# Order of the first loads, batch 0's split and the slot of the maxima in a two-layer attention kernel

### Which function is being tuned?

```python
# layer 0: 16 heads of 32; emb = cond[:, None, :]
scale, shift = split(emb @ W_emb + b_emb)
xn = rms_norm(x, g_norm) * (1 + scale) + shift
q, k, v = heads(xn @ W_qkv)
q, k = rms_norm(q, g_q), rms_norm(k, g_k)
o = softmax(q @ k.T * 32 ** -0.5) @ v
x = x + o + o @ W_out
# layer 1: one head of 16 (index 1), over the 512 channels as positions
xt = x.transpose(0, 2, 1)                      # cond is the mask
q, k, v = xt @ Wq[1], xt @ Wk[1], xt @ Wv[1]
scores = q @ k.T / 4 * mask_k + (1 - mask_k) * -1e30
head = (softmax(scores) * mask_q) @ v
x = x + (tile(head, 16) @ Wo).transpose(0, 2, 1)
```

### Which lines change?

The loads of W_out, W_o and layer 1's projections move from slot -46 to slot -30, behind the load of batch 1's tokens. Batch 0's normalised tokens are split into high and low parts by ScalarE and VectorE instead of GpSimd; the later batches stay on GpSimd. The splits of the four parts of W_qkv stand at slots -33, -31 and -29 on both engines. The maxima move from slot -8 to -7 and the shift from -4 to -3.

```diff
-MAX = (-8, 1, H)
-SHIFT = (-4, 4, NG)
+MAX = (-7, 1, H)
+SHIFT = (-3, 4, NG)
...
-MODULATION, FIRST_WEIGHTS, LAST_WEIGHTS = -33, -33, -30
+MODULATION, WEIGHTS = -33, {-33: (0,), -31: (1,), -29: (2, 3)}
...
                 sp.dma_start(gk_bc[:], g_k.partition_broadcast(P)).then_inc(s_gains, 16)
+
+            def load_late_weights():
                 sp.dma_start(w_out_in[:], W_out.rearrange("(c p) n -> p c n", p=P)).then_inc(s_wout, 16)
...
                 if s == FIRST:
                     load_weights()
+                if s == FIRST + H:
+                    load_late_weights()
...
                 for n, _k in due(s, *X_SPLIT):
-                    x_split(n)
+                    if n > 0:
+                        x_split(n)
...
+            def first_x_hi():
+                act.wait_ge(a_xnT, 4)
+                a.activation(xn_hi[:], xn_T[:], ACT.Copy).then_inc(s_xhi, 1)
...
             for s in range(FIRST, LAST):
-                if s == FIRST_WEIGHTS:
-                    weights_hi(0)
-                    weights_hi(1)
-                if s == LAST_WEIGHTS:
-                    weights_hi(2)
-                    weights_hi(3)
+                for c in WEIGHTS.get(s, ()):
+                    weights_hi(c)
...
                 for n, j in due(s, *X_T):
                     modulate(n, j)
+                if s == X_SPLIT[0]:
+                    first_x_hi()
...
+            def first_x_lo():
+                dve.wait_ge(s_xhi, 1)
+                v.tensor_tensor(xn_lo[:], xn_T[:], f32(xn_hi[:]), ALU.subtract).then_inc(s_xlo, 1)
...
                 if s == MODULATION:
                     all_modulations()
-                    for c in range(KC):
-                        weights_lo(c)
+                for c in WEIGHTS.get(s, ()):
+                    weights_lo(c)
+                if s == X_SPLIT[0]:
+                    first_x_lo()
```

More of the change, by code:

```diff
@@ L232, in build @@
         v_recip1 = sem("v_recip1")
-        g_xhi, g_xlo, g_kgain, g_nt, g_y, g_olo, g_xn, g_x, g_pad0, g_pad = map(
-            sem, ["g_xhi", "g_xlo", "g_kgain", "g_nt", "g_y", "g_olo", "g_xn", "g_x", "g_pad0", "g_pad"])
+        s_xhi, s_xlo = sem("s_xhi"), sem("s_xlo")
+        g_kgain, g_nt, g_y, g_olo, g_xn, g_x, g_pad0, g_pad = map(
+            sem, ["g_kgain", "g_nt", "g_y", "g_olo", "g_xn", "g_x", "g_pad0", "g_pad"])
         block = ctx.enter_context(nc.Block())
@@ L380, in x_split @@
                 wait(pool, p_qkv, at(n, 6, 0))
-                g_.tensor_scalar(xn_hi[:], xn_T[:], 1.0, 0.0, ALU.mult, ALU.add).then_inc(g_xhi, 1)
-                pool.wait_ge(g_xhi, at(n, 1, 1))
-                g_.tensor_tensor(xn_lo[:], xn_T[:], f32(xn_hi[:]), ALU.subtract).then_inc(g_xlo, 1)
+                g_.tensor_scalar(xn_hi[:], xn_T[:], 1.0, 0.0, ALU.mult, ALU.add).then_inc(s_xhi, 1)
+                pool.wait_ge(s_xhi, at(n, 1, 1))
+                g_.tensor_tensor(xn_lo[:], xn_T[:], f32(xn_hi[:]), ALU.subtract).then_inc(s_xlo, 1)
             def k_gain(f, t):
@@ L452, in x_squares @@
                 wait(act, g_x, at(n, 2, 0))
-                wait(act, g_xlo, at(n, 1, 0))
+                wait(act, s_xlo, at(n, 1, 0))
                 wait(act, v_ms, at(n - 1, 4, 0))
@@ L483, in qk_square @@
                 if j < 2:
-                    act.wait_ge(g_xlo, at(f, 1, 1))
+                    act.wait_ge(s_xlo, at(f, 1, 1))
                 else:
@@ L843, in qk_product @@
                     use("ab"[j % 2], a_raw, at(f, 4, j + 1))
-                    pe.wait_ge(g_xlo, at(f, 1, 1))
+                    pe.wait_ge(s_xlo, at(f, 1, 1))
                 t, k = j // 2, j % 2
```

### What did one profiled run look like?

How to read it: one execution, slowest core, us unless ns; L and a number is a source line. 1 busy time by engine, 2 the same in 40 slices (tenths; PEclk the granted TensorE clock), 3 DMA queues, 4 the chain that set the end, 5 groups by cost and what they waited for, 6 DMA issues and landing times.

```text
span 540.5 us, 8857 instructions
## 1 busy us (share of the span) xinstructions
PE 451.5 (84%) x2877; PEld 320.3 (59%) x2877; DVE 308.5 (57%) x600; ACT 289.4 (54%) x646; POOL 150.4 (28%) x315
## 2 busy tenths in 40 slices
PE   5488688799988999889987998899889977976754
PEld 1266566487666776667665866677667644634431
DVE  0626258665558454865486547755685566546361
ACT  2536444476467547755675566655664555355330
POOL 2368343243423232323242323330331000100100
PEclk9689797899999899999998999999989977977955
DMA  7942823736632553345433463245324753111011
GB/s 306 262 62 88 224 59 99 244 81 165 205 70 60 156 160 116 99 125 163 144 98 85 152 175 95 65 124 180 93 53 119 224 144 90 31 56 43 1 39 39
DMA packets 39796, 64.77 MB, mean 120 GB/s; under 512 B 5172, under 2 KB 22848, under 8 KB 39752
## 3 DMA queue, kind: packets, MB, share of 16 engines
q1 hardware_dynamic: 39752, 64.22, 41.7%
HBM read 43.10 MB, written 20.97 MB: 119 GB/s over the span
## 4 chain that ended last, share of the span: by engine, by line
PE 49%; DVE 15%; issue 15%; SPq 5%; DMA 5%; POOL 5%; ACT 4%; DVEq 0%; ACTq 0%; POOLq 0%
PE ps_b L829 10%; PE ps_o L913 10%; PE ps_a L829 9%; PE ps_max L885 4%; PE ps_logit L899 3%; DVE maxima L674 3%; PE ps_d L923 3%; DMA qk_stack<-heads_dram 2%; PE ps_d L944 2%; DVE e L728 2%; DMA x_in<-in_x_dram 2%; SPq L260 2%; DVE e_lo L734 2%; DVE head_ms L654 2%; PE ps_c L938 1%
## 5 line engine op out<-in xcount | busy, mean ns | idle before, releaser
L674 DVE TENSOR_REDUCE maxima<-ps_max 128x2 f32<-128x512 f32 x128 | 88.3, 690 | 127.0 <-PE ps_max L885 126.7
L510 ACT ACTIVATE e<-ps_logit 128x512 f32<-128x512 f32 x128 | 76.1, 595 | 108.9 <-PE ps_logit L899 108.2
L405 POOL TENSOR_TENSOR o_lo<-o_n,o_hi 128x256 fp32r<-128x256 f32 x32 | 24.4, 763 | 215.1 <-ACT o_hi L524 215.1
L885 PEld LDWEIGHTS ps_max<-qk_stack 96*128 96x128 f32 x256 | 49.3, 198 | 24.3 <-issue 8.1
L885 PE MATMUL ps_max<-qk_stack 96*128 96x256 f32 x256 | 54.8, 297 | 10.7 <-DMA qk_stack<-heads_dram 10.7
L899 PE MATMUL ps_logit<-qk_stack 97*128 97x256 f32 x256 | 57.8, 309 | 5.3 <-ACT e L510 5.3
L829 PE MATMUL ps_a<-wqkv_hi,xn_hi 128*128 128x512 f32 x96 | 42.6, 443 | 7.0 <-issue 4.8
L899 PEld LDWEIGHTS ps_logit<-qk_stack 97*128 97x128 f32 x256 | 41.3, 199 | 9.8 <-ACT e L510 7.4
L944 PE MATMUL ps_d<-ident_r,e 128*128 128x128 f32 x128 | 23.5, 313 | 27.0 <-DVE e_lo L734 27.0
L829 PE MATMUL ps_b<-wqkv_hi,xn_hi 128*128 128x512 f32 x96 | 42.1, 438 | 0.0
L913 PE MATMUL ps_o<-e,v_all 128*32 128x256 f32 x512 | 40.2, 439 | 0.0
(11 more groups left out here) (139 smaller groups left out, 984.9 us busy)
## 6 DMA issues: line engine op xcount, KB each, us to landing
heads_dram<-heads_T SPq DMA_DIRECT2D x32, 512.0 KB, 4.1
qk_stack<-heads_dram SPq DMA_DIRECT2D x128, 128.0 KB, 3.9
qk_stack<-heads_dram SPq DMA_DIRECT2D x32, 256.0 KB, 3.5
x_in<-in_x_dram SPq DMA_DIRECT2D x8, 512.0 KB, 3.6
x<-in_x_dram SPq DMA_DIRECT2D x8, 512.0 KB, 3.6
out_dram<-x SPq DMA_DIRECT2D x8, 512.0 KB, 2.8
w_qkv_in<-in_L_cond_W_qkv_dram SPq DMA_DIRECT2D x4, 768.0 KB, 11.3
w_emb_in<-in_L_cond_W_emb_dram SPq DMA_DIRECT2D x4, 512.0 KB, 6.6
```

The source lines that it names most:

```text
L405: g_.tensor_tensor(o_lo[:, g], o_n[g % 2][:], f32(o_hi[:, g]), ALU.subtract).then_inc(g_olo, 1)
L510: a.activation(e[h % (2 * G)][:].rearrange("p t n -> p (t n)"), ps_logit[:], ACT.Exp).then_inc(a_e, 1)
L674: v.tensor_reduce(maxima[:, h // G, :, h % G], ps_max[h % 2][:].rearrange("p (t n) -> p t n", t=NT), AX.X, ALU.max).then_inc(v_max, 1)
L885: ins = mm(ps_max[h % 2][:, t * N:(t + 1) * N], q_stack[0:SHIFT_ROW, h, t * P:(t + 1) * P], k_stack[0:SHIFT_ROW, h, :], start=True, stop=True)
```

### How long did it take before?

| what | value |
|---|---|
| time, median of 3 | 542.73 us |
| profiled execution: its time | 542.58 us |
| profiled execution: its span | 540.5 us |
| TensorE busy | 451.5 us, 84% |
| VectorE busy | 308.5 us, 57% |
| ScalarE busy | 289.4 us, 54% |
| GpSimd busy | 150.4 us, 28% |
| mean granted TensorE clock | 0.912 |

### What was predicted before the run?

The prediction took TensorE to bound the middle of the kernel but not its beginning, where the change acts. It summed 542.7 - 4.3 (start) - 2.0 (slot) = 536.4 us, range 532.5 to 540.0 us.

### Faster or slower?

New time over old: 0.9753, so faster.

The changed kernel takes 530.15 us (median of 4 runs, 528.45 to 532.08); the kernel before took 543.12 us beside it (4 runs, 542.07 to 544.60). The ratio is 0.9753 with a 95% interval of 0.9714 to 0.9793, about 13 us faster. The prediction was 536.4 us with a range of 532.5 to 540.0: the direction was right, the gain was twice the forecast.

The account below looks back on a forecast made before the run.

Parts of the forecast that it names:

- The start: Kernel's beginning: batch 1's tokens issue near 21.4 us, Q copy at about 31, normalisation ends near 35.3; 4.3 us gained.
- The split on ScalarE and VectorE: At the beginning: batch 0's split off GpSimd starts the first product perhaps 0.5 us earlier, within the 4.3 us.
- The slot: Maxima one slot later put half a product ahead of the first stacked-rows wait, filling about 2 of 10.7 us.
- The way to a slower end: Shift rows 0.3 us late in each of 32 groups: 9.6 us outweighs the gain, about 546 us; slower chance 0.04.
- Off the path: Steady batches: their work does not change, and the late weights are needed only much later.

### Why was the prediction right in direction and wrong in size?

**Main cause.** The change cut the time in which TensorE stood idle in the start, waiting for the stacked rows that the maxima read, and the low clock behind such waits, and it brought the whole start forward. Two parts of it carry this, about equally. The loads of W_out, W_o and layer 1's projections moved behind batch 1's tokens, and nothing else, gave 6.2 us (ratio 0.9886). Maxima and shift one slot later gave 7.6 us alone (0.9861), and with them put back the changed kernel lost 6.7 of its 13.4 us (0.9877 instead of 0.9753). The two halves add up: 0.9877 for the new loads and splits with the old slots, times 0.9861 for the slots alone, is 0.9740, and the whole change gave 0.9753.

**The start: right in mechanism, its size nearly right.** The prediction said that batch 1's tokens, no longer behind the late weights, free ScalarE to copy batch 0's first Q product at about 31 us, that GpSimd's memset then becomes the limit, and that the stage gives 4.3 us. The copy came at 29.07 us instead of 36.24, the memset ended at 31.57, the normalisation of batch 1 ended 4.8 us earlier, and the transposes of batch 0's heads came 5.1 us earlier. Timed, new loads and splits with the old slots gave 6.7 us, with an interval of 2.4 to 10.9. Something was missed in addition: with the old order the tokens took 10.80, 13.56 and 14.27 us from issue to landing in three profiled executions, and landed at 34.4, 35.0 and 37.8 us. Where they landed last, the copy was 3.4 us later and the transposes 5.2 us later than in the first. That the size came near is in part luck: with the load order changed alone the transposes were 3.2 us earlier, and a further 4.0 us came from a clock that stayed high behind waits as long in sum as before. No term of the prediction held that, and what keeps the clock up there is open.

**The split on ScalarE and VectorE: undersized, and not by itself.** It was priced at 0.5 us. In the traces the first product started at 24.41 us instead of 26.10; with the split put back on GpSimd and all else changed it started at 28.12, and the kernel was 2.8 us slower by its ratio. With the old slots the split added next to nothing to the new load order (0.9877 against 0.9886). GpSimd's half of the split took 2.35 us in the kernel before and 3.7 to 3.9 us in three others, as it ran into VectorE's weight splits, and VectorE's pair of these took 5.50 to 5.79 us beside it and 3.43 alone. The Trainium skill, "SBUF — State Buffer", section "SBUF: two separate sides", says that VectorE with two inputs from SBUF and GpSimd share a pair of ports as an exclusive lock, held by whichever starts first. By that rule the traces agree: where VectorE started first (22.90 against 22.94 us) GpSimd took 3.92 us; where GpSimd started first (23.65 against 23.84 us) it took 2.35 us, and VectorE's pair took 5.50 us instead of 3.43.

**The slot: the step that failed.** The prediction put 2 us on it: half a product of batch 1 would fill part of the 10.7 us for which TensorE waits for stacked rows. The first of the four waits did shrink by that, from 4.48 to 2.55 us. But each later wait also got work ahead of it, and these went from 6.2 us together (10.7 less 4.48) to 2.4 us (4.9 less 2.55); that was missed. With the slots moved alone the waits for stacked rows were 2.8 us in all, and with the slots alone put back they were 13.5. And the low clock behind the waits had no term in the sum at all. From the transposes of batch 0's heads to the exp of the 14th head, nearly the same matmuls (320 and 318), the time went from 66.82 to 57.38 us, 9.4 us less: 5.0 us less idle time and 4.4 us less busy time, and the busy time fell because fewer of these matmuls ran at the lower of TensorE's two levels (1.2 instead of 2.4 GHz, 0.63 instead of 0.39 us for a matmul of 128x512). With the slots moved alone the same stretch was 10.8 us shorter, 6.8 idle and 4.0 busy. In the time of the whole kernel the slots are worth 6.7 to 7.6 us and not 2; less than the stretch shows, as the part behind it was 1.4 to 3.0 us longer in the traces with the new slots, which is not explained.

That idle time brings the low clock was tried with matmuls that do nothing but fill three of the waits. They raised the clock of 60 to 110 us from 0.83 to 0.97 and took 3.6 us off the stretch with 9.1 us more work in it, and the kernel was 3.4 us faster (ratio 0.9937, 0.9898 to 0.9976). The Trainium skill, "TensorE: Matmul & The Clock Gate", section "What's actually happening", says that the clock is set by how busy the engine has recently been; the filler run agrees. It doesn't follow every wait: with the load order changed alone the matmul behind a wait of 3.51 us took 0.40 us, while in the changed kernel those behind a wait of 2.55 us took 0.63 us. The rows for this term were in the profile before: the clock digits of the four slices from 54 to 108 us are 7, 9, 7 and 8.

**The way to a slower end: not taken.** The prediction feared that the shift's rows would come late in each group when only three slots stand between shift and logits. After the change no wait of TensorE for these rows is in the trace. With only two slots it appeared in two groups of 32, 2.2 us in all, and that kernel was still the fastest, 526.05 us (ratio 0.9653).

**Off the path.** The steady part did not get faster, as forecast: from the 14th exp to the end it is 422.0 us before and 424.2 after. Across all eight traces this part lies between 421.2 and 427.0 us, and that spread is not explained.

### What carries over to other kernels?

Price a wait of TensorE in a start-up stretch by its length and by the work at the low clock that may stand behind it: here 4.4 us of busy time went with 5.0 us of idle time when useful matmuls moved into the waits. In a DMA queue that issues in order, put what an in-order engine will stand at ahead of bulk that is needed later: batch 1's tokens took 10.8 to 14.3 us from issue to landing with the bulk ahead of them, and 3.5 to 3.8 us in the five traces with the bulk behind. A distance between producer and consumer that a full pipeline hides is paid while it fills: try one slot less at a time, and go by the time of the kernel, as the second slot here was still a gain (0.9653 against 0.9753) although the last consumer had begun to wait.

### What did the runs show of the hardware?

- Issuing a DMA on SyncE isn't of constant cost. The same four loads of W_o took 8.69 us to issue behind 6 MB of loads issued in the 6.4 us ahead of them, and 2.48 us in the changed kernel, where 5 MB of those had landed and 1.5 MB (batch 1's tokens and W_out) had been issued just ahead of them.
- The same operation of GpSimd, 128x1024 with two inputs, took 2.35 us where it began 0.19 us before VectorE's split, and 3.92 us where VectorE's began 0.04 us before it.
- The fillers, 37 matmuls whose results nothing reads, made the kernel 3.4 us faster: a clock of 0.97 instead of 0.83 from 60 to 110 us was won with about 9 us of them.
- The same kind of wait can leave the clock up or bring it down: the matmul behind 3.51 us of idle time took 0.40 us in one kernel, those behind 2.55 us took 0.63 us in another.
